# A graph-transformer layer on one core: four small loads and a zero fill change queues, one search changes its place

## The chip, the cores and the metric

The kernel runs on one core of a Trainium2 chip. The metric is the device time of one execution in microseconds (us). Three executions before the change took 3199.55, 3211.59 and 3214.26 us; the median is 3211.59.

## The reference

x has 6250 rows (graph nodes) of 512 features. 100,000 edges (src, dst), sorted by dst, join them. The layer computes, after a layer norm xn of x:

```python
feat_src, feat_dst, feat_v = xn @ W_src + b_src, xn @ W_dst + b_dst, xn @ W_val + b_val   # 8 heads of 64
el, er = (feat_src * attn_l).sum(-1), (feat_dst * attn_r).sum(-1)
e = leaky_relu(el[src] + er[dst], 0.2)
a = softmax of e over the edges of one dst
gnn = segment_sum(feat_v[src] * a, dst)
mix = linear attention of xn (random features, exp), times Wo
x1 = x + gnn + mix
gates = layernorm(x1) @ gate_w          # 8 experts, Sinkhorn with 8 rounds, top 781 rows of each expert
out = x1 + (rows routed to their experts, written back and divided by count + 1)
```

## The kernel before

Nodes are laid out as 125 partitions times 50 rows. A group is two rows of every partition, 250 nodes, so there are 25 groups (G). NXI = 6 buffers hold the loaded groups.

**Stage 1, layer norm and logits.** SyncE (SP) loads x group by group (`load_x`, L377) and stores the source logits (`store_el`, L383). VectorE (DVE) takes the statistics of group g+1 (`stats`, L1206) and then normalizes group g (`norm`, L1213, L1216). ScalarE (ACT) gives the standard deviation (L965), TensorE (PE) transposes (L651) and ACT copies the columns to `xnT_all` (L969). PE multiplies them with the folded logit weights and turns the result back, ACT copies it (L976, L980). After group 1 DVE folds the weights once (`fold_logit_weights`, L1220 to L1229), for which it waits for all six loads on `elr_params`. A buffer of x is loaded anew when PE has transposed its group (`xn_transposed`).

**First edges.** GpSimd (POOL) looks up for each of the 50 rows a block of dst indices (L531, 50 indirect DMAs, each for 125 nodes). DVE counts in them how many are below the node (`first_edge`, L1182, L1183): the first 25 columns behind 18 groups, the other 25 behind the last group. `all_edges` adds them up and raises `row_ready` to 2. `first_row` then needs one column moved by a partition (`tb`, L411, an SP DMA) and ends ahead of a memset (L1262) for which PE waits at the start of stage 2 (`dve_misc`).

**Stage 2, projections.** PE works through 25 groups with the weights w_k, w_vg, w_v and w_q that SP loads at its start (L396 to L404), on columns that SP copies from `xnT_all` to `xT` in two buffers (`load_xT`, L417). Values go to DRAM (`store_val`, L423).

**POOL's stream.** When all logits are stored (`el_written`) and the indices src_i are there (`idx_loaded`), POOL issues 800 gathers of logits (`gather_logits`, L545) in 13 blocks, from block 12 down to block 0; between block 8 and block 7 stand a gather of 16 heads (L552) and 50 scatters to `er_starts` (L558), which SP has filled with zeros before (L405). Then come 800 gathers of values (L587), the first of which waits until PE has turned every block (`seg_t_psum`, L802).

**Stage 3 and the softmax.** The attention output, then segment maxima by scans on DVE (L1368), and a loop over the blocks 12 to 0 (L1384 to L1389) that consumes each block of logits as PE turns it. **Stage 4** multiplies and sums the gathered values; a ring holds 32 tiles. **Stage 5** is routing and experts.

At its start ACT issues seven loads, of indices for the search and of the logit parameters (L949 to L954), then src_i (L955), dst_i (L956), gw (the gate weights, L958) and smi (16 chunk heads, L959), and only then its first deviation.

Of the kernel before, what the change touches and what calls it, by code (L numbers as in the profile page):

```python
# [14 lines left out]
P = 125  # L15
# [4 lines left out]
G = N // GT  # L20
C = H // 2
NCH = 16
# [121 lines left out]
def gps_layer(nc, x, srcT, dstT, dst, W_src, b_src, W_dst, b_dst, W_val, b_val, attn_l, attn_r,  # L144
              Wq, Wk, Wv, Wo, omega_q, omega_k, gate_w, experts, out):
    ctx = ExitStack()
    with ctx:
# [222 lines left out]
        def _(sp_):  # L370
# [16 lines left out]
            with nc.allow_non_contiguous_dma(reason="32-byte rows"):  # L387
                for g in range(G):
                    if g + NXI < G:
                        load_x(g + NXI)  # L390
                    if g >= LOGLAG + 1:
                        store_el(g - LOGLAG - 1)
                for g in range(G - LOGLAG - 1, G):
                    store_el(g)
                eng.wait_ge(S["welr_ready"], 1)
                eng.dma_start(w_k, Wk.rearrange(wv4, p=128)).then_inc(S["proj_params"], 16)  # L396
                eng.dma_start(w_vg, W_val.rearrange(wv4, p=128)).then_inc(S["val_params"], 16)
                eng.dma_start(w_v, Wv.rearrange(wv4, p=128)).then_inc(S["proj_params"], 16)
                eng.wait_ge(S["consts_ready"], 2)
                for o_, m_ in ((omk, omega_k), (omq, omega_q)):  # L400
                    for r in range(2):
                        eng.dma_start(o_[F * r:F * r + F, F * r:F * r + F], m_).then_inc(S["omega_params"], 16)
                eng.dma_start(bval[:, :], b_val.partition_broadcast(P)).then_inc(S["val_params"], 16)
                eng.dma_start(w_q, Wq.rearrange(wv4, p=128)).then_inc(S["proj_params"], 16)  # L404
                eng.dma_start(er_starts.rearrange("(p a r) h -> p a (r h)", p=P, a=16),  # L405
                              blank.unsqueeze(1).to_broadcast([P, 16, 400])).then_inc(S["er_zeroed"], 16)


            eng.wait_ge(S["row_ready"], 2)
# [4 lines left out]
            def load_xT(g, b, used):  # L414
                if used is not None:
                    eng.wait_ge(S["v_psum"], used)
                eng.dma_start(xT[b], xnT_all[:, :, bass.ds(g * GT, GT)]).then_inc(xT_loaded[b], 16)  # L417
# [5 lines left out]
                    eng.dma_start(tile_rows(val_tab, 2 * g + j), vout[:, j, :]).then_inc(val_written[j], 16)  # L423

            load_xT(0, 0, None)
            def trip(i):
                load_xT(2 * i + 1, 1, 4 * i)
                store_val(2 * i, 0)
                load_xT(2 * i + 2, 0, 4 * i + 2)
                store_val(2 * i + 1, 1)  # L430
# [70 lines left out]
        def _(eng):  # L501
# [28 lines left out]
            for t in range(T):  # L530
                eng.indirect_dma_start(out=look[:, P * t:P * t + P].bitcast(INT32), out_offset=None, in_=dst.rearrange("(a b) -> a b", b=P),  # L531
                                       in_offset=bass.IndirectOffsetOnAxis(ap=slot_g[:, t:t + 1], axis=0))\
                    .then_inc(S["looked_up_a" if t < HALF else "looked_up_b"], 16)

            eng.wait_ge(S["row_ready"], 2)
            eng.wait_ge(S["el_written"], 16 * G)
            eng.wait_ge(S["idx_loaded"], 32)

            def gather_logits(k):
                if k + 2 < NB:  # L540
# [7 lines left out]
            for k in range(NB - 1, NB - 1 - EARLY, -1):  # L548
                gather_logits(k)

            eng.wait_ge(S["heads_in"], 32)
            eng.indirect_dma_start(out=sm[0:NCH, 0, :], out_offset=None, in_=er_tab[:, :],  # L552
                                   in_offset=bass.IndirectOffsetOnAxis(ap=smi[0:NCH, 0, 0:1], axis=0)).then_inc(S["chunk_er"], 16)
            eng.wait_ge(S["er_zeroed"], 16)
# [72 lines left out]
        def _(pe):  # L627
# [65 lines left out]

            pe.wait_ge(S["val_params"], 32)
            pe.wait_ge(S["proj_params"], 48)
            pe.wait_ge(S["omega_params"], 80)
            pe.wait_ge(S["elr_ready"], G)
            pe.wait_ge(S["dve_misc"], 1)

# [138 lines left out]

            pe.wait_ge(S["hi_ready"], 1)
            pe.wait_ge(S["weights_kept"], NB)  # L840
            zb16 = zrow.bitcast(BF16)

            def block_sums(c, lo, hi):
# [100 lines left out]
        def _(act):  # L944
# [7 lines left out]
            for d_, a_ in ((s_al, attn_l.rearrange("h f -> (h f)")), (s_ar, attn_r.rearrange("h f -> (h f)")),  # L952
                           (s_bs, b_src), (s_bd, b_dst)):
                act.dma_start(d_, a_.partition_broadcast(128)).then_inc(S["elr_params"], 16)  # L954
            act.dma_start(src_i[:, :], srcT).then_inc(S["idx_loaded"], 16)  # L955
            act.dma_start(dst_i[:, :], dstT).then_inc(S["idx_loaded"], 16)  # L956
            with nc.allow_non_contiguous_dma(reason="small"):
                act.dma_start(gw[:, :, :], gate_w.rearrange("o (k p) e -> p (o k) e", p=128)).then_inc(S["omega_params"], 16)  # L958
                act.dma_start(smi[0:NCH, 0, 0:1], dst.rearrange("(c r) -> c r", c=NCH)[:, 0:1]).then_inc(S["heads_in"], 16)  # L959

            act.wait_ge(S["consts_ready"], 2)

# [191 lines left out]
        def _(v):  # L1154
# [22 lines left out]
            def first_edge(lo, hi, sem_):  # L1177
                v.wait_ge(sem_, 16 * (hi - lo))
                n_ = hi - lo
                l3 = look[:, P * lo:P * hi].rearrange("p (t n) -> p t n", n=P)  # L1180
                i3 = look[:, P * lo:P * hi].bitcast(INT32).rearrange("p (t n) -> p t n", n=P)
                st.done(v.tensor_tensor(out=l3, in0=i3, in1=node[:, lo:hi].unsqueeze(2).to_broadcast([P, n_, P]), op=ALU.is_lt))  # L1182
                st.done(v.tensor_reduce(out=tmp[:, lo:hi], in_=l3, axis=AX.X, op=ALU.add))  # L1183
# [62 lines left out]
            first_tile()  # L1246
            stats(0, 0, 0)
            trip(0)
            st.n -= 3 * NXI
            with v.Fori(1, G // NXI - 1) as i:  # L1250
                trip(i)
            st.end(G // NXI - 1)
            first_edge(0, HALF, S["looked_up_a"])
            trip(G // NXI - 1)
            norm(G - 1, 0)
            first_edge(HALF, T, S["looked_up_b"])
            all_edges()
# [52 lines left out]
                v.tensor_copy(kvb[h_, :, h_], kv4[h_, :, h_]).then_inc(S["kvb_ready"], 4)  # L1310
            v.wait_ge(S["dve_misc"], 2 * C + 1)

            v.wait_ge(S["idx_loaded"], 32)
            v.wait_ge(S["er_started"], 16 * T)
            v.wait_ge(S["heads_in"], 32)
            v.tensor_scalar(negdst[:, :], dst_i[:, :], -1.0, None, ALU.mult).then_inc(S["negdst_ready"], 1)

            def divide(g, b):
# [345 lines left out]
```

## Time and profile before

| | |
|---|---|
| median of 3 runs | 3211.59 us (3199.55 to 3214.26) |
| the profiled execution | 3214.74 us, its span 3212.9 us |
| PE busy | 2574.7 us (80%) |
| POOL busy | 2233.1 us (70%) |
| DVE busy | 1614.5 us (50%) |
| ACT busy | 993.4 us (31%) |
| chain that ended last, by engine | PE 48%, DMA 18%, DVE 12%, POOL 9%, issue 9% |
| HBM read and written | 286.69 MB and 55.25 MB |

The page gives the busy time of each engine over the span. The chain follows the work that ended last back from step to step. A row of the timeline has the start, the duration, the engine, the line and what was written from what, and in brackets how long the engine was idle before it and what ended that. ACTq, SPq and POOLq are the engines' instruction queues; a DMA issue stands there for as long as the queue was held by it.

### The profile page before, as it was taken

The page shows a single profiled execution, that of the slowest core. Times are in us where ns is not written, and L with a number is a line of the kernel's source. Part 1 is how long each engine was busy: PE and PEld are TensorE (multiplying, and loading weights), DVE is VectorE, ACT ScalarE, POOL GpSimd, SP SyncE. Part 2 cuts the span into 40 slices and gives each one's busy share as a digit, 9 for nine tenths or more (in the row PEclk, how much of TensorE's full clock was granted, in tenths as well). Part 3 has the DMA queues.
Part 4 walks back from the last instruction along what each step waited for, and adds up shares of the span by engine and source line. Part 5 has one row for each costly group of instructions (what it writes and reads, how often), then busy time and mean ns, then how long its engine had stood idle before and what let it go on. Part 6 is the DMA issues. An engine that isn't in the chain of part 4 may idle for free.

```text
span 3212.9 us, 47573 instructions
## 1 busy us (share of the span) xinstructions
PE 2574.7 (80%) x10455; PEld 1791.2 (56%) x10456; DVE 1614.5 (50%) x2925; ACT 993.4 (31%) x2564; POOL 2233.1 (70%) x1846
## 2 busy tenths in 40 slices
PE   4749999999999978884586677788888888934998
PEld 2427776667766754442354455566666766723443
DVE  5702222222222248888854555555666666767332
ACT  1302222222222210002354454454555556500111
POOL 7187777777777777787777777777777777600454
PEclk9969999999999999996699998987999899855999
DMA  4341111111111123331466667767777777630111
GB/s 151 109 111 39 29 29 29 31 30 29 29 29 33 28 76 99 100 99 34 135 172 173 175 182 179 184 183 184 189 192 192 194 190 194 185 111 0 44 51 38
DMA packets 276651, 342.28 MB, mean 107 GB/s; under 512 B 164904, under 2 KB 184079, under 8 KB 276469
## 3 DMA queue, kind: packets, MB, share of 16 engines
q0 software_dynamic: 218592, 227.11, 30.7%
q1 hardware_dynamic: 52189, 97.76, 9.3%
q10 hardware_dynamic: 5812, 16.77, 1.6%
q8 instruction: 21, 0.34, 0.0%
q14 instruction: 37, 0.30, 0.0%
HBM read 286.69 MB, written 55.25 MB: 106 GB/s over the span
## 4 chain that ended last, share of the span: by engine, by line
PE 48%; DMA 18%; DVE 12%; POOL 9%; issue 9%; DVEq 2%; ACTq 1%; SPq 0%; ACT 0%; POOLq 0%
PE ps L633 47%; DMA R<-val_tab,src_i 9%; POOL R L587 9%; DMA work<-in_x_dram 5%; DMA xm_tab<-work 3%; DMA tb<-tb 1%; DVE work L1322 1%; DVE R L1438 1%; DVE work L1532 1%; PE ps L920 1%; DVEq L1438 1%; DVE R L1387 0%; DVEq L241 0%; DVE R L1419 0%; DVE R L1368 0%
## 5 line engine op out<-in xcount | busy, mean ns | idle before, releaser
L633 PE MATMUL ps<-R,work 125*125 (+3 forms) x5240 | 1668.3, 473 | 254.3 <-DVE R L1438 202.5
L633 PEld LDWEIGHTS ps<-R,work 125*125 125x125 f32 (+2 forms) x5240 | 993.9, 197 | 833.9 <-issue 693.5
L545 POOL DMA_INDIRECT R<-el_tab,src_i x800 | 1004.4, 1255 | 340.6 <-issue 340.6
L587 POOL DMA_INDIRECT R<-val_tab,src_i x800 | 984.3, 1230 | 287.5 <-issue 208.7
L1438 DVE TENSOR_TENSOR R<-R,ps (+1 forms) x800 | 520.6, 692 | 139.0 <-DVE ps L1427 131.4
L1096 ACT ACTIVATE work<-work 125x125 f32<-125x125 f32 x900 | 277.8, 309 | 498.1 <-PE ps L633 472.6
L633 PE MATMUL ps<-work,R 128*128 128x250 f32 x1600 | 358.7, 383 | 49.1 <-DVE work L1262 49.1
L1093 ACT ACTIVATE work<-work,negdst 125x125 f32<-125x125 f32 x900 | 353.5, 393 | 65.7 <-issue 37.5
L633 PEld LDWEIGHTS ps<-work,R 128*128 128x128 f32 x1600 | 308.3, 194 | 86.1 <-issue 49.1
L1427 DVE COPY ps<-R (+1 forms) x401 | 69.9, 175 | 296.4 <-POOLq L593 224.5
L1274 DVE TENSOR_TENSOR R<-ps,R 125x512 f32<-125x512 f32 x50 | 34.6, 692 | 354.4 <-PE ps L633 354.4
L611 POOL DMA_INDIRECT R<-out_dram,work x56 | 55.7, 995 | 199.9 <-DVEq L1605 183.1
L1322 DVE RECIPROCAL work<-ps 128x1000 f32<-128x1000 f32 x25 | 160.1, 6402 | 15.2 <-PE ps L633 15.1
L633 PE MATMUL ps<-R 128*128 (+6 forms) x524 | 129.0, 393 | 28.0 <-DVEq L1601 14.4
L1149 ACT ACTIVATE work<-ps 128x448 f32<-128x448 f32 x56 | 30.4, 544 | 336.1 <-PE ps L920 336.1
L633 PEld LDWEIGHTS ps<-R 128*128 128x128 f32 (+3 forms) x524 | 81.0, 161 | 74.5 <-issue 33.9
L620 POOL DMA_INDIRECT out_dram<-R,work x56 | 54.1, 965 | 96.6 <-DVE R L1621 96.6
L1621 DVE SCALAR_TENSOR_TENSOR R<-ps,work,R 112x512 f32<-112x512 f32 x56 | 42.0, 751 | 148.3 <-PE ps L633 148.3
L1281 DVE TENSOR_SCALAR work<-ps 125x512 f32<-125x512 f32 x50 | 34.6, 692 | 157.1 <-PE ps L633 157.1
L1013 ACT ACTIVATE work<-ps 125x512 f32<-125x512 f32 x50 | 29.9, 597 | 246.5 <-PE ps L633 246.5
L633 PE MATMUL ps<-work 125*128 125x129 f32 (+1 forms) x500 | 74.2, 287 | 38.9 <-issue 38.9
L633 PE MATMUL ps<-omk,work 128*125 128x128 f32 x400 | 87.1, 309 | 21.4 <-DVE work L1282 21.4
(251 smaller groups left out, 2164.8 us busy)
## 6 DMA issues: line engine op xcount, KB each, us to landing
work<-in_x_dram SPq DMA_DIRECT2D x50, 500.0 KB
R<-el_tab,src_i POOLq DMA_INDIRECT x800
R<-val_tab,src_i POOLq DMA_INDIRECT x800, 5.8
val_tab<-R SPq DMA_DIRECT2D x50, 253.9 KB
work<-R SPq DMA_DIRECT2D x25, 500.0 KB, 3.5
xm_tab<-work ACTq DMA_DIRECT2D x25, 500.0 KB
work<-xm_tab SPq DMA_DIRECT2D x50, 250.0 KB
out_dram<-R SPq DMA_DIRECT2D x50, 250.0 KB
```

The costliest lines, as they stand in the source:

```text
L545: eng.indirect_dma_start(out=ELP[:, g, c, :], out_offset=None, in_=el_tab[:, :], in_offset=bass.IndirectOffsetOnAxis(ap=src_i[:, t:t + 1], ...
L587: eng.indirect_dma_start(out=ring[:, slot, :], out_offset=None, in_=val_tab[:, :], in_offset=bass.IndirectOffsetOnAxis(ap=src_i[:, 2 * u + ...
L611: eng.indirect_dma_start(out=xs[q], out_offset=None, in_=out[:, :], in_offset=bass.IndirectOffsetOnAxis(ap=xs_tok[:, n:n + 1], axis=0), bo ...
L620: eng.indirect_dma_start(out=out[:, :], out_offset=bass.IndirectOffsetOnAxis(ap=xs_tok[:, n:n + 1], axis=0), in_=ys[q], in_offset=None, bo ...
L633: return pe.matmul(o, l, r, start=start, stop=stop)
L1093: fn(absd[s][0:P, :], iota_f[0:P, :], ACT.Abs, bias=negdst[:, bass.ds(2 * u + s, 1)]).then_inc(S["act_step"], 1)
L1096: fn(onehot[s][0:P, :], absd[s][0:P, :], ACT.Relu, scale=-1.0, bias=1.0).then_inc(S["onehot_ready"], 1)
L1274: v.tensor_tensor(out=vout4[:, j, :, 0:F], in0=ps[0:P, 2, :].rearrange("p (h f) -> p h f", h=H), in1=bval.rearrange("p (h f) -> p h f", h= ...
L1322: st.done(v.reciprocal(rq.rearrange("p (b n) -> p b n", b=2), two(2 * b)))
L1427: v.tensor_copy(weights2[:, bass.ds(u % WPAIRS, 1), :].rearrange("p a h -> p (a h)"), EW2[:, bass.ds(u, 1), :].rearrange("p a h -> p (a h) ...
L1438: v.tensor_tensor(out=r3, in0=r3, in1=w_, op=ALU.mult).then_inc(S["msg_ready"], 1)
L1621: v.scalar_tensor_tensor(out=ys[m % NX], in0=ps[0:SLOT, 6 + m % 2, :], scalar=of_slot(2, n), in1=x_, op0=ALU.mult, op1=ALU.add).then_inc(S ...
```

## The change

Five things move:

- The loads of gw, smi and dst_i go from ACT's queue to SP's, behind the first `load_xT` of stage 2.
- The zero fill of `er_starts` goes on SP's queue from ahead of the column move and of the first `load_xT` to behind it and behind these three loads.
- The load of src_i goes from ACT's queue to POOL's, behind the 50 lookups.
- The first half of the search (`first_edge`) is done behind 12 groups, not 18.
- The waits follow: `omega_params` counts 64, not 80; `heads_in` counts 64 (gw, smi, dst_i and the er table), not 32, and PE waits for it ahead of stage 4; `idx_loaded` counts 16.

```diff
@@ SyncE
                 eng.dma_start(w_q, Wq.rearrange(wv4, p=128)).then_inc(S["proj_params"], 16)
-                eng.dma_start(er_starts.rearrange("(p a r) h -> p a (r h)", p=P, a=16),
-                              blank.unsqueeze(1).to_broadcast([P, 16, 400])).then_inc(S["er_zeroed"], 16)
...
             load_xT(0, 0, None)
+            with nc.allow_non_contiguous_dma(reason="small"):
+                eng.dma_start(gw[:, :, :], gate_w.rearrange("o (k p) e -> p (o k) e", p=128)).then_inc(S["heads_in"], 16)
+                eng.dma_start(smi[0:NCH, 0, 0:1], dst.rearrange("(c r) -> c r", c=NCH)[:, 0:1]).then_inc(S["heads_in"], 16)
+                eng.dma_start(dst_i[:, :], dstT).then_inc(S["heads_in"], 16)
+                eng.dma_start(er_starts.rearrange("(p a r) h -> p a (r h)", p=P, a=16),
+                              blank.unsqueeze(1).to_broadcast([P, 16, 400])).then_inc(S["er_zeroed"], 16)
@@ GpSimd
+            eng.dma_start(src_i[:, :], srcT).then_inc(S["idx_loaded"], 16)
             eng.wait_ge(S["row_ready"], 2)
             eng.wait_ge(S["el_written"], 16 * G)
-            eng.wait_ge(S["idx_loaded"], 32)
+            eng.wait_ge(S["idx_loaded"], 16)
...
-            eng.wait_ge(S["heads_in"], 32)
+            eng.wait_ge(S["heads_in"], 64)
@@ TensorE
-            pe.wait_ge(S["omega_params"], 80)
+            pe.wait_ge(S["omega_params"], 64)
...
             pe.wait_ge(S["weights_kept"], NB)
+            pe.wait_ge(S["heads_in"], 64)
@@ ScalarE
-            act.dma_start(src_i[:, :], srcT).then_inc(S["idx_loaded"], 16)
-            act.dma_start(dst_i[:, :], dstT).then_inc(S["idx_loaded"], 16)
-            with nc.allow_non_contiguous_dma(reason="small"):
-                act.dma_start(gw[:, :, :], gate_w.rearrange("o (k p) e -> p (o k) e", p=128)).then_inc(S["omega_params"], 16)
-                act.dma_start(smi[0:NCH, 0, 0:1], dst.rearrange("(c r) -> c r", c=NCH)[:, 0:1]).then_inc(S["heads_in"], 16)
@@ VectorE
             trip(0)
-            st.n -= 3 * NXI
-            with v.Fori(1, G // NXI - 1) as i:
+            trip(1)
+            first_edge(0, HALF, S["looked_up_a"])
+            st.n -= 2 * 3 * NXI
+            with v.Fori(2, G // NXI) as i:
                 trip(i)
-            st.end(G // NXI - 1)
-            first_edge(0, HALF, S["looked_up_a"])
-            trip(G // NXI - 1)
+            st.end(G // NXI)
             norm(G - 1, 0)
...
-            v.wait_ge(S["idx_loaded"], 32)
             v.wait_ge(S["er_started"], 16 * T)
-            v.wait_ge(S["heads_in"], 32)
+            v.wait_ge(S["heads_in"], 64)
```

## Rows read from the trace of the kernel before

**Rows 1.** Page, costliest groups: POOL's two streams (busy, mean ns, idle before them)

```profile
L545 POOL DMA_INDIRECT R<-el_tab,src_i x800 | 1004.4, 1255 | 340.6 <-issue 340.6
L587 POOL DMA_INDIRECT R<-val_tab,src_i x800 | 984.3, 1230 | 287.5 <-issue 208.7
```

**Rows 2.** Timeline of POOL at the ends of its two streams

```profile
159.26 1.21 POOL L545 DMA_INDIRECT R<-el_tab,src_i  x1 [60.81 <-issue]
...
1499.12 1.25 POOL L545 DMA_INDIRECT R<-el_tab,src_i  x1 [0.30 <-issue]
...
1521.84 1.21 POOL L545 DMA_INDIRECT R<-el_tab,src_i  x1 [0.30 <-issue]
...
1533.67 1.66 POOL L587 DMA_INDIRECT R<-val_tab,src_i  x1 [8.61 <-issue]
...
1586.02 1.21 POOL L587 DMA_INDIRECT R<-val_tab,src_i  x1 [1.28 <-PE ps L633]
```

**Rows 3.** Timeline of ACT's queue at the start

```profile
5.75 0.63 ACTq L954 DMA_DIRECT2D R<-in_L_gnn_b_dst_dram  x1
6.41 8.05 ACTq L955 DMA_DIRECT2D src_i<-in_srcT_dram  x1
14.48 6.91 ACTq L956 DMA_DIRECT2D dst_i<-in_dstT_dram  x1
...
28.48 9.97 ACTq L959 DMA_DIRECT2D smi<-in_dst_dram  x1
```

**Rows 4.** Timeline of DVE in stage 1

```profile
40.16 0.17 DVE L1213 RECIPROCAL work<-work 125x2 f32<-125x2 f32 x1 [18.29 <-ACT work L965]
...
44.85 2.28 DVE L1222 TENSOR_TENSOR R<-R 128x2048 f32<-128x2048 f32 x1
...
113.29 0.70 DVE L1206 BATCH_NORM_STATS2 work<-work 125x6 f32<-125x512 f32 x1 [1.00 <-DMA work<-in_x_dram]
...
120.32 3.41 DVE L1182 TENSOR_TENSOR R<-R,noff 125x3125 f32<-125x3125 int32 x1
...
143.22 0.68 DVE L1206 BATCH_NORM_STATS2 work<-work 125x6 f32<-125x512 f32 x1
...
148.32 0.17 DVE L1213 RECIPROCAL work<-work 125x2 f32<-125x2 f32 x1 [1.91 <-ACT work L965]
```

**Rows 5.** DMA issues: KB each, us from issue to landing (single ones)

```profile
R<-in_L_mix_Wq_dram SPq DMA_DIRECT2D x1, 1024.0 KB, 14.0
...
R<-in_L_gnn_b_dst_dram ACTq DMA_DIRECT2D x1, 256.0 KB, 31.1
...
gw<-in_L_ffn_gate_w_dram ACTq DMA_DIRECT2D x1, 16.0 KB, 38.5
...
sm<-er_tab,smi POOLq DMA_INDIRECT x1, 2.3
```

**Rows 6.** Stretches of stage 1: busy of each engine, clock, DMA share, GB/s

```profile
66.00:98.00 32.00, 28.68 (x153) 15.71 (x153) 23.52 (x58) 15.29 (x33) 25.89 (x21) 0.95 0.46 146
101.00:139.00 38.00, 26.14 (x137) 14.72 (x136) 29.51 (x62) 13.39 (x31) 0.00 (x0) 0.91 0.33 127
```

**Rows 7.** Timeline of SP's queue between stages 1 and 2

```profile
162.16 1.13 SPq L404 DMA_DIRECT2D R<-in_L_mix_Wq_dram  x1
...
165.34 30.38 SPq L411 DMA_DIRECT2D tb<-tb  x1
```

**Rows 8.** Timeline of DVE and PE, start of stage 2 and of its second group

```profile
203.92 0.16 DVE L1196 TENSOR_TENSOR tb<-tb 125x1 f32<-125x1 f32 x1 [42.61 <-DMA tb<-tb]
...
205.76 0.76 PE L633 MATMUL ps<-work,R 128*128 128x250 f32 x1 [49.08 <-DVE work L1262]
...
245.71 4.60 PE L633 MATMUL ps<-work,R 128*128 128x250 f32 x21
```

**Rows 9.** Timeline of PE and DVE at the last block of logits

```profile
1531.55 1.10 PE L802 MATMUL ps<-ident,R 125*128 125x125 f32 x4 [2.35 <-DVE R L1384]
...
1537.70 0.68 DVE L1384 TENSOR_TENSOR R<-R,ps 128x500 f32<-128x500 f32 x1
```

## The prediction, made before the changed kernel ran

> **What bounds the kernel now.** I read the page's busy line first: PE 80%, POOL 70% of the span. PE's share is an average, so I went to the chain of waits. It runs through DMA and issue in stage 1, through one DMA of 0.5 KB (`tb`) between stages 1 and 2, through PE in stage 2, DMA in stage 3, DVE in the softmax, and in stage 4 through POOL's gathers and their DMAs. The chain does not show that POOL has its own, nearly unbroken line below it. That stands in the costliest groups [rows 1]: the 800 gathers of logits are busy for 1004.4 us and idle for 340.6 us, and all of that idle time ends by "issue", so no engine ever makes them wait once they run; the 800 gathers of values are busy for 984.3 us. The reader should see two places where POOL does wait [rows 2]: 60.81 us ahead of the first gather of logits (159.26), and 8.61 us between the streams (1533.67). The last gather of logits is issued at 1521.84, only 10 us before PE turns that block (1531.55) and 16 us before DVE takes it (1537.70) [rows 9]. So whatever PE gains ahead of that place is worth no more than these few us, plus what POOL's first gather gains.
>
> **Stage 1, start.** ACT spends 6.41 to 38.45 us on four issues that the change removes from it [rows 3]; DVE stands 18.29 us for ACT's first deviation and normalizes at 40.16 [rows 4]. Without them ACT is free at 6.38, DVE normalizes at about 22, and the next thing late is the parameter load for the fold: b_dst, issued at 5.75, lands 31.1 us later, at 36.9 [rows 3, 5]. It stands ahead of the four loads in its queue, so I leave its landing where it is. The fold starts at 44.85 now [rows 4]; it moves by 44.85 - 36.9 = 8.0 us, and with it all loads of x from group 8 on.
>
> From there the loads of x are the bound: DVE waits for them (1.00 us at 113.29) [rows 4]. While the lookups run the DMAs move 146 GB/s, and 21 lookups of 62.5 KB (125 rows of 125 indices) in 32 us are 41 of it, so x gets 105; afterwards it is 127 [rows 6]. The lookups end at 159.26 - 60.81 = 98.45 in both kernels, so 8.0 us of head start at the lower rate are worth 8.0 x 105/127 = 6.6 us at the end of the stream.
>
> src_i then travels inside that stream instead of before it: 390.6 KB. The trace has no plain load on POOL's queue. Ends: nothing (other engines carry it), or 0.4 MB at 127 GB/s = 3.1 us (the same ones carry it, as the share of 0.33 means that 5.3 of 16 carry x [rows 6]). I take 2.0. POOL itself pays one issue of some 1.5 us in its 60.81 us of idle time; if that cover were gone it would cost those 1.5 us.
>
> The Trainium skill, DMA: Bandwidth & Descriptors, "Why a DMA increments its semaphore by 16 and not by 1", says that a transfer uses the largest number of engines up to 16 that divides its slowest dimension (5 for 125 partitions, which the share of 0.33 bears out), but that some direct copies from GpSimd get all 16. By that exception src_i would cost 5/16 of 3.1, 1.0 us, and the sum would be 1 us better; no row here shows it.
>
> **Stage 1, first search.** `first_edge` is two passes of 3.41 us and small gaps, 6.9 us. Today they lie at 120.32 behind 18 groups; DVE is behind the stream from there on, has no wait for x at group 24 (143.22) and pays 1.91 us for ACT ahead of its last group (148.32) [rows 4]. Behind 12 groups, at about 86 us, the pass lies in a stretch in which DVE waits for x anyway. A load of 512,000 bytes takes 4 us at 127 GB/s; of six buffers three or more are in flight, 12 us, against a pause of 6.9, so I see no gap in the stream (if there were one, it would cost up to 6.9). Worth: the 1.91, up to 1 of lag, and about 1 in the PE and ACT work behind the last group, which no longer starts with a backlog. I take 3.9 to 4.1; bounds 0 and 5.
>
> So the logits are stored and POOL's first gather starts earlier by 6.6 - 2.0 + 4.1 = 8.7 us (bounds 2 and 12): at 150.6, not 159.26.
>
> **Stages 1 to 2.** SP issues `tb` at 165.34 behind the zero fill of 3125 KB, and its queue is held for 30.38 us [rows 7]; DVE waits 42.61 us for it, and PE 49.08 us for the memset behind it, till 205.76 [rows 8]. With the fill behind the columns, the last weight is late next: w_q lands at 162.16 + 14.0 = 176.2 now [rows 5, 7], 167.5 then. `tb` and the columns follow it (nothing to 4 us, I take 2.0, the landing of a small transfer being 2.3 [rows 5]), and DVE's rest is 205.76 - 203.92 = 1.8. PE starts at 171.3 and gains 34.4 us (bounds 28 and 38). All that stays in SP's queue behind the first columns (gw, smi, dst_i, the zero fill) is ahead of the second columns, which PE needs 245.71 - 205.76 = 40.0 us after its start, at 211.3. The fill takes 203.92 - 176.2 = 27.7 us, dst_i 3.1, gw and smi with their few KB perhaps 1, the columns 2: 205. They fit, with 6 us to spare. The waits on `heads_in` guard things that stage 4 and POOL's 289th issue need, hundreds of us later, and cost nothing.
>
> **Where the gain of PE ends.** 34.4 us earlier, DVE's loop would take block 0 at 1503.3. POOL's last gather of logits is issued at 1521.84 - 8.7 + 1.9 = 1515.0. The 1.9 is new: DVE's loop slows POOL's issues beside it; 14 of them take 1523.05 - 1499.12 = 23.9 us and 0.3 of gap [rows 2], 24.2, where 14 x 1.51 would be 21.2, that is 0.43 for each of 7 blocks. The loop now lies beside the gathers for 11.5 blocks: 4.5 more, 1.9 us. So PE waits for POOL: landing 2.3 (the one gather of heads [rows 5]; bounds 2 and 4.5), 0.2 and the four transposes 1.10 [rows 9], then POOL's restart, now 1533.67 - 1532.65 = 1.0. The first gather of values comes 4.6 us behind the issue of the last one of logits, not 11.83: 7.2 us gained. DVE takes block 0 at 1518.7; 15.4 of PE's 34.4 us are lost in this wait.
>
> **The sum.** POOL's second stream starts 8.7 - 1.9 + 7.2 = 14.0 us earlier. Its wait of 1.28 us for the ring at 1586.02, and a smaller one behind it, go too, since PE comes 5 us earlier still: 1.3. From there POOL sets the pace, and stages 4 and 5 are unchanged: 15.3 us. The profiled execution took 3214.74 us, so it would take 3199.4. It stands 3.15 us above the median of 3211.59; from the median the sum gives 3196.3. I take 3198 between them.
>
> **The rivals.**
>
> *Smaller.* The head start is lost: b_dst lands later, or the pause at 86 us opens a gap in the loads of x. Then 6.6 (or 6.9) go from the sum: 8.7 us remain, 3206. For it: the pause is 6.9 us, and b_dst waited 31.1 us for 256 KB beside x. Against: b_dst's place in its queue is the same, and the stream has loads in flight. The Trainium skill, DMA: Bandwidth & Descriptors, "Issuing engines are not separate DMA queues", speaks for this one: starting DMAs from several engines saves only the time to start them, which it calls usually small. By it the first loads' move brings almost nothing and the time would be near 3206; on ACT that time was 32 us here [rows 3], so the trace does not agree that it is small. Chance 0.20.
>
> *Larger.* PE's side sets the end, not POOL's: the whole 34.4 us arrive, 3180.3. For it: PE waits 49.08 us for something that goes away, and stage 2 is PE's. It needs POOL's 800 gathers to take 19 us less than now. Against: their idle time ends by "issue" alone [rows 1], so nothing in the change speeds them. Chance 0.12.
>
> *Slower.* SP's new convoy holds the second columns. gw took 38.5 us to land for 16 KB [rows 5], and dst_i, gw and smi held ACT's queue from 14.48 to 38.45, 24.0 us [rows 3]. If both repeat on SP: 171.3 + 24.0 + 38.5 + 27.7 = 261.5 for the second columns. PE then stands 50 us ahead of its second group, and stage 2 ends 16 us later than now: 3230. It decides as soon as the second columns land behind 245.71, the start of the second group now. For it: these rows. Against: gw stood behind src_i and dst_i beside x then, and now the queue ahead is empty. Chance 0.06.
>
> **How the numbers follow.** The forecast has 0.62, with a range of its own of 3190 to 3205. The others have 0.20, 0.12 and 0.06. The range of 3183 to 3211 leaves out most of the larger and the slower case. About 0.5%, 16 us, is what a measurement of this kernel can tell from no change: faster means below 3195.5. The forecast lies 2.5 us above that line; I give 0.28 of its 0.62 to the faster side, and all of the larger case: 0.40. Same: 0.34 and 0.20, 0.54. Slower: 0.06.
>
> **What would show it.** ACT's first deviation near 20 us; the fold near 37; the first search near 86 with DVE's wait for x behind it gone for some groups only; the first gather of logits near 150.6; PE's stage 2 near 171 and its second group 40 us later without a wait for columns; DVE idle for some 15 us ahead of block 0 of its loop, with PE's last turn following POOL's last gather by 2 to 3 us; the first gather of values near 1519.7. It is wrong if POOL's first gather is later than 157, if PE waits for columns at its second group, or if DVE's loop ends without a wait.

## The result, and the profile after

| | before | after |
|---|---|---|
| median, us (29 runs each) | 3211.28 | 3196.67 |
| lowest to highest, us | 3199.55 to 3223.45 | 3186.61 to 3213.07 |
| ratio, with its 95% interval | | 0.9956 (0.9945 to 0.9967) |
| the profiled execution, us (span) | 3214.74 (3212.9) | 3182.47 (3180.1) |

The change makes the kernel 14 us faster by the ratio (0.0044 x 3211), 14.6 by the medians: below the 0.5% that the prediction set as its bound for "faster", and 1.3 us from the predicted 3198. The two profiled executions differ by 32 us, more than twice that. One execution of either kernel lies up to 16 us from its median, so the size of the gain is read from the medians, and from the traces only where things happen.

The timeline of GpSimd (POOL) in the changed kernel, at its first gather of logits, beside VectorE's long scan, at its last gather of logits and its first gather of values (start, duration, engine, line, operation, idle time before it and what ended it):

```profile
150.75 1.25 POOL L551 DMA_INDIRECT R<-el_tab,src_i  x1 [47.73 <-DMA el_tab<-negdst]
...
1441.54 16.43 POOL L551 DMA_INDIRECT R<-el_tab,src_i  x1 [0.31 <-issue]
1458.27 4.20 POOL L551 DMA_INDIRECT R<-el_tab,src_i  x1 [0.30 <-issue]
...
1514.72 1.20 POOL L551 DMA_INDIRECT R<-el_tab,src_i  x1 [0.30 <-issue]
...
1519.60 1.58 POOL L593 DMA_INDIRECT R<-val_tab,src_i  x1 [1.67 <-issue]
```

These answer to [rows 2]: the first gather 8.5 us earlier, the last one 7.1, the first gather of values 14.07; POOL's 8.61 us of idle time between its streams have become 1.67.

The timeline of VectorE (DVE) in stage 1 and at the end of it:

```profile
21.81 0.14 DVE L1215 RECIPROCAL work<-work 125x2 f32<-125x2 f32 x1
...
36.35 2.29 DVE L1224 TENSOR_TENSOR R<-R 128x2048 f32<-128x2048 f32 x1 [9.14 <-DMA R<-in_L_gnn_b_dst_dram]
...
83.95 3.41 DVE L1184 TENSOR_TENSOR R<-R,noff 125x3125 f32<-125x3125 int32 x1
...
111.85 0.69 DVE L1208 BATCH_NORM_STATS2 work<-work 125x6 f32<-125x512 f32 x1 [2.79 <-DMA work<-in_x_dram]
...
136.53 0.69 DVE L1208 BATCH_NORM_STATS2 work<-work 125x6 f32<-125x512 f32 x1 [0.99 <-DMA work<-in_x_dram]
...
168.51 0.16 DVE L1198 TENSOR_TENSOR tb<-tb 125x1 f32<-125x1 f32 x1 [15.68 <-DMA tb<-tb]
```

Against [rows 4]: the wait of 18.29 us for ScalarE is gone and the fold runs 8.5 us earlier, released by the load of b_dst; the first search stands at 83.95; DVE waits for x up to the last group, where it was behind before. The wait for `tb` is 15.68 us, not 42.61 [rows 8].

SyncE's queue between the stages, against [rows 7]:

```profile
153.69 1.55 SPq L404 DMA_DIRECT2D R<-in_L_mix_Wq_dram  x1
155.29 2.15 SPq L409 DMA_DIRECT2D tb<-tb  x1
157.49 1.93 SPq L415 DMA_DIRECT2D work<-R  x1
...
165.80 2.09 SPq L428 DMA_DIRECT2D er_starts<-R  x1
167.94 25.24 SPq L415 DMA_DIRECT2D work<-R  x1
```

The instruction behind the zero fill is still held, now for 25.24 us, but it is the load of the second columns. TensorE's (PE) timeline shows that this costs nothing, for the second group starts 39.7 us behind the first, with no wait:

```profile
170.29 8.68 PE L639 MATMUL ps<-work,R 128*128 128x250 f32 x32 [22.10 <-DMA work<-R]
...
209.96 4.39 PE L639 MATMUL ps<-work,R 128*128 128x250 f32 x20
```

PE is 35.5 us earlier than in [rows 8]. What becomes of it stands in one line of DVE's timeline, at block 0 of its pass over the logits; in [rows 9] that instruction had no wait:

```profile
1518.68 0.68 DVE L1385 TENSOR_TENSOR R<-R,ps 128x500 f32<-128x500 f32 x1 [17.37 <-PE ps L808]
```

That row names PE; what PE waited for there stands in its own timeline. In [rows 9] it was DVE, for 2.35 us, and now it is POOL's last gather of logits:

```profile
1517.50 1.07 PE L808 MATMUL ps<-ident,R 125*128 125x125 f32 x4 [24.65 <-DMA R<-el_tab,src_i]
```

The page's chain of waits says the same for the whole program (shares of the span by engine, then by line):

```profile
POOL 41%; PE 18%; issue 16%; DMA 14%; DVE 8%; DVEq 3%; ACTq 0%; ACT 0%; POOLq 0%; SPq 0%
POOL R L551 32%; PE ps L639 17%; DMA R<-val_tab,src_i 11%; POOL R L593 8%; POOL er_starts L564 2%; DMA work<-in_x_dram 1%; DMA R<-in_L_gnn_b_dst_dram 1%; DVEq L241 1%; DVEq L1439 1%; DVE R L1439 1%; DVE work L1533 1%; PE ps L927 1%; DVE R L1420 0%; DVE R L1476 0%; DVE work L1479 0%
```

Before, PE had 48% of that chain and POOL 9%. The work is the same; which of two streams is the later one has changed.

### The profile page after: what moved, and what is told of

Read it like the earlier page. It is cut to its first block, busy times and chain, and to the rows that moved or that the text cites. A ratio compares the mean times of both kernels' runs of the same rounds, so it can differ in the third digit from the quotient of the medians.

```text
span 3180.1 us, 47571 instructions
## 1 busy us (share of the span) xinstructions
PE 2562.0 (81%) x10455; PEld 1778.7 (56%) x10456; DVE 1611.4 (51%) x2925; ACT 993.6 (31%) x2564; POOL 2230.3 (70%) x1847
## 4 chain that ended last, share of the span: by engine, by line
POOL 41%; PE 18%; issue 16%; DMA 14%; DVE 8%; DVEq 3%; ACTq 0%; ACT 0%; POOLq 0%; SPq 0%
POOL R L551 32%; PE ps L639 17%; DMA R<-val_tab,src_i 11%; POOL R L593 8%; POOL er_starts L564 2%; DMA work<-in_x_dram 1%; DMA R<-in_L_gnn_b_dst_dram 1%; DVEq L241 1%; DVEq L1439 1%; DVE R L1439 1%; DVE work L1533 1%; PE ps L927 1%; DVE R L1420 0%; DVE R L1476 0%; DVE work L1479 0%
## 5 line engine op out<-in xcount | busy, mean ns | idle before, releaser
L639 PEld LDWEIGHTS ps<-R,work 125*125 125x125 f32 (+2 forms) x5240 | 981.5, 195 | 833.1 <-issue 704.4
L1323 DVE RECIPROCAL work<-ps 128x1000 f32<-128x1000 f32 x25 | 160.0, 6402 | 14.4 <-PE ps L639 14.3
L1151 ACT ACTIVATE work<-ps 128x448 f32<-128x448 f32 x56 | 30.5, 544 | 336.2 <-PE ps L927 336.2
```

The costliest lines, as they stand in the source:

```text
L639: return pe.matmul(o, l, r, start=start, stop=stop)
L1323: st.done(v.reciprocal(rq.rearrange("p (b n) -> p b n", b=2), two(2 * b)))
```

## The experiments

**The theory.** Two streams meet at the first gather of values: POOL's 800 gathers of logits on one side, PE's groups with DVE's pass behind them on the other. The later one sets the time. In the kernel before PE's side was later, by 7 and 15 us in its two profiles (POOL's idle time there above the 1.67 of the changed kernel); in the changed one POOL's is, and all that PE gains beyond it is lost in DVE's wait for block 0. **Rivals:** PE's side sets the end in both; or the moved loads and the moved search bring nothing, since the same DMA engines carry the same bytes.

The measure is the start of the first gather of values, because whole times scatter by more than most parts are worth. POOL's idle time ahead of it tells which side was later: 1.5 to 1.8 us where POOL was (its last gather lands, PE turns it, POOL restarts), more where it stood waiting. All runs together; two kernels that stand again are further profiles of them, and the ratios are to the kernel before:

| kernel | first gather of logits | PE, stage 2 | last gather of logits | idle | first gather of values | ratio (95%) |
|---|---|---|---|---|---|---|
| before | 159.26 | 205.76 | 1521.84 | 8.61 | 1533.67 | |
| before, again | 157.21 | 203.72 | 1515.37 | 17.01 | 1536.02 | |
| zero fill alone | 157.91 | 177.16 | 1526.54 | 1.67 | 1531.43 | 1.0003 (0.9986 to 1.0019) |
| loads alone | 154.13 | 201.23 | 1510.63 | 18.97 | 1532.80 | 0.9979 (0.9964 to 0.9995) |
| after, fill in front | 151.39 | 198.54 | 1507.26 | 17.03 | 1527.93 | 0.9980 (0.9964 to 0.9995) |
| after | 150.75 | 170.29 | 1514.72 | 1.67 | 1519.60 | 0.9956 (0.9945 to 0.9967) |
| after, again | 151.59 | 171.04 | 1516.88 | 1.77 | 1521.86 | 0.9957 (0.9941 to 0.9973) |
| after, third | 150.65 | 170.21 | 1513.14 | 1.55 | 1517.89 | |
| after, PE delayed | 151.04 | 170.47 | 1509.68 | 6.71 | 1520.02 | 0.9955 (0.9939 to 0.9970) |
| after, scan cut | 150.58 | 169.85 | 1511.36 | 1.59 | 1516.16 | 0.9924 (0.9904 to 0.9944) |
| after, scan cut, passes coarse | 151.49 | 170.92 | 1499.69 | 2.54 | 1505.43 | 0.9918 (0.9895 to 0.9942) |
| before, scan cut | 158.45 | 205.69 | 1503.28 | 32.51 | 1539.01 | 1.0050 (1.0030 to 1.0070) |

### The zero fill alone

```diff
-                eng.dma_start(er_starts...)        # ahead of tb and the first columns
             load_xT(0, 0, None)
+                eng.dma_start(er_starts...)
```

> The kernel before, with the zero fill alone issued behind the first load of columns; the four small loads and the search stay where they were. The measure is the start of the first gather of value rows in the trace (before: 1533.67 us; after: 1519.60), since whole times scatter by more than the parts are worth. Theory (GpSimd's stream of logits gathers sets the end of stages 2 and 3, and what TensorE gains beyond it is lost in VectorE's wait for block 0): TensorE's stage 2 starts about 25 us earlier than before, its second group no longer waits for columns, but the first logits gather stays at 159.3, so the first value gather comes only 6 to 7 us earlier, near 1527, and VectorE waits some 15 to 20 us for block 0. Rival (TensorE sets the end): the first value gather comes about 25 us earlier, near 1508.

Measured: PE starts 28.6 us earlier than before (177.16), and POOL's timeline has

```profile
157.91 1.21 POOL L546 DMA_INDIRECT R<-el_tab,src_i  x1 [58.93 <-issue]
...
1526.54 1.21 POOL L546 DMA_INDIRECT R<-el_tab,src_i  x1 [0.30 <-issue]
...
1531.43 1.58 POOL L588 DMA_INDIRECT R<-val_tab,src_i  x1 [1.67 <-issue]
```

So POOL's side is now the later one, and of 28.6 us 2.2 arrive; DVE waits 18.96 us for block 0. The rival's 1508 falls. The theory's 1527 is missed too: the last gather of logits comes 4.7 us later than before, though the first came 1.4 earlier. Where these 6 us went stands in the last section. In the time the fill's move alone shows nothing.

### The loads alone

The four small loads moved as in the change, the fill and the search where they were.

> The kernel before, with the four small loads moved (three to SyncE behind the first load of columns, one to GpSimd behind its lookups); zero fill and search stay where they were. Theory: the fold of the logit weights comes about 8.5 us earlier (near 36), the whole of stage 1 ends 5 to 7 us earlier, so the first logits gather starts near 154 (before 159.3) and TensorE's second group, which still waits behind the zero fill, near 239 (before 245.7); the first value gather comes 5 to 7 us earlier, near 1528. Rival (the same DMA engines carry the same bytes, so a load on another queue brings nothing): fold and first gather move by less than 2 us, first value gather at 1532 to 1534.

Measured, DVE's fold, then POOL:

```profile
37.22 2.29 DVE L1224 TENSOR_TENSOR R<-R 128x2048 f32<-128x2048 f32 x1 [9.11 <-DMA R<-in_L_gnn_b_dst_dram]
```

```profile
154.13 1.24 POOL L551 DMA_INDIRECT R<-el_tab,src_i  x1 [54.68 <-DMA el_tab<-negdst]
...
1510.63 1.20 POOL L551 DMA_INDIRECT R<-el_tab,src_i  x1 [0.30 <-issue]
...
1532.80 1.66 POOL L593 DMA_INDIRECT R<-val_tab,src_i  x1 [18.97 <-issue]
```

Fold and first gather come as the theory said; so the loads' move brings 4 to 5 us at the end of stage 1, and there the rival that it brings nothing falls. At the first gather of values it does not: 1532.80 lies within the rival's 1532 to 1534, and the theory's 1528 is missed. PE's side is still the later one (POOL waits 18.97 us), and of PE's 4.5 us only 0.9 are left there: from PE's start to DVE's long scan it is 1275.2 us here (201.23 to 1476.46) and 1271.6 before, a scatter of stages 2 and 3 that later runs show too. In the time 0.9979 is 6.7 us, with an interval from 1.6 to 11.6.

### TensorE delayed by 21 us

```diff
-                for c in range(C):
-                    for k in range(KC):
-                        last = mm(chunk(0, c, 0, GT), w_k..., xT[b]..., k == 0, k == KC - 1)
+                for rep in range(4 if isinstance(g, int) and g == 0 else 1):
+                    for c in range(C):
+                        for k in range(KC):
+                            last = mm(chunk(0, c, 0, GT), w_k..., xT[b]..., k == 0, k == KC - 1)
```

> The changed kernel, with the first group's 16 key matmuls of stage 2 done four times over (into the same place, the last one counts): about 48 matmuls more, some 13 us by the 8.68 us of 32, ahead of all else that TensorE does in stage 2. Theory (GpSimd's gathers set the end): the first value gather stays at 1519 to 1521 us, and VectorE's wait for block 0 shrinks from 17.4 us to about 4; the time is that of the changed kernel. Rival (TensorE's side sets the end): the first value gather and the time come 13 us later, near 1532.

The trace has 96 matmul records more, so the ballast weighs 29.97 - 8.68 = 21.3 us, not 13. Its line in PE's timeline, and POOL's:

```profile
170.47 29.97 PE L639 MATMUL ps<-work,R 128*128 128x250 f32 x128 [22.00 <-DMA work<-R]
```

```profile
1509.68 1.63 POOL L551 DMA_INDIRECT R<-el_tab,src_i  x1 [0.30 <-issue]
...
1520.02 1.66 POOL L593 DMA_INDIRECT R<-val_tab,src_i  x1 [6.71 <-issue]
```

Twenty-one us of additional work in front of everything that PE does in stages 2 and 3, and the first gather of values stands where three profiles of the changed kernel have it (1517.89 to 1521.86); the time is the same (0.9955 and 0.9956). PE's side is now just the later one (6.71 us of idle time in POOL, no wait of DVE at block 0): the ballast used up the 17 to 24 us of cover. That the start is the same to the us is partly chance: POOL's last gather comes 5.0 us earlier than in the first profile of the changed kernel (1509.68 against 1514.72), and POOL then stands some 5 us for PE (6.71 against 1.67). Against 21.3 us this is little, for by the rival the first gather of values would stand near 1541. This settles it against the rival that PE sets the end in the changed kernel.

### VectorE's scan cut, on the changed kernel

```diff
-            st.done(v.tensor_tensor_scan(out=scan_x, data0=scan_p[:, 0:CL], data1=scan_m, initial=0.0, ...))
+            for k in range(NB):
+                lo, hi = columns(k)
+                st.done(v.tensor_tensor_scan(out=scan_x[:, lo:hi], data0=scan_p[:, lo:hi], data1=scan_m[:, lo:hi],
+                                             initial=scan_x[:, lo - 1:lo] if k else 0.0, ...))
...
```

The two passes over 6250 columns behind it are cut into the same 13 pieces.

> The changed kernel, with VectorE's scan over 6250 columns and the two passes over 6250 columns behind it cut into 13 pieces of 500 each. In the changed kernel one gather of GpSimd lasts 16.43 us beside the scan and the next 4.20 us, against 1.20 us otherwise. Theory (GpSimd's stream sets the end, and the uncut scan holds it): gathers go on between the pieces at 1.5 to 2.5 us each, the last logits gather comes 10 to 15 us earlier (near 1502 instead of 1514.7), the first value gather near 1507, the time 10 to 14 us below the changed kernel's. Rival (the scan does not hold GpSimd, or TensorE's side sets the end): the long gathers or the first value gather at 1518 to 1522 stay.

The uncut scan and the first of the two passes in the changed kernel, in DVE's timeline:

```profile
1441.00 13.18 DVE L1369 TENSOR_TENSOR_SCAN R<-R 128x6250 f32<-128x6250 f32 x1
1454.21 3.42 DVE L1371 TENSOR_SCALAR R<-R 128x6250 f32<-128x6250 f32 x1
```

Measured with the cut, POOL beside the first pieces:

```profile
1447.44 2.08 POOL L551 DMA_INDIRECT R<-el_tab,src_i  x1 [0.30 <-issue]
1449.82 1.20 POOL L551 DMA_INDIRECT R<-el_tab,src_i  x1 [0.30 <-issue]
1451.32 2.09 POOL L551 DMA_INDIRECT R<-el_tab,src_i  x1 [0.30 <-issue]
```

and the pieces in DVE's timeline, 30.5 us where the uncut three took 13.18 + 3.42 + 3.48 = 20.1:

```profile
1443.42 16.21 DVE L1374 TENSOR_TENSOR_SCAN R<-R 128x500 f32<-128x500 f32 x13
1459.67 7.22 DVE L1378 TENSOR_SCALAR R<-R 128x500 f32<-128x500 f32 x13
...
1467.18 7.09 DVE L1383 TENSOR_SCALAR R<-R,work 128x500 f32<-128x500 f32 x13
```

No gather is longer than 2.1 us there. POOL's stream has a gap about every 66 DMAs (the expectations call it a ring gap; the last section has more). From the gap ahead of the scan to the first gather of values it is 150.1 us (1366.09 to 1516.16) instead of 164.5 (1355.10 to 1519.60): 14.4 us, as expected. In this one profile the gaps before it had cost POOL 10 us more than in the first of the changed kernel, so the first gather of values is only 3.4 us earlier, and the expectation of 1507 is missed; the time, over 6 runs, is 10 us below the changed kernel's (0.9924 against 0.9956).

The Trainium skill, SBUF — State Buffer, "SBUF: two separate sides", says that VectorE and GpSimd share one pair of ports as an exclusive lock: of a GpSimd instruction and a VectorE instruction in a two-port mode or with two SBUF inputs (the latter only against a GpSimd instruction that reads SBUF), the one that starts first keeps it for its whole length. The trace agrees in kind: the scan reads two arrays, and the gather that began 0.54 us into it, uncut, ended behind the scan and the pass after it, at 1457.97, and with pieces of 1.25 us it is never held for more than one.

### The same cut on the kernel before

> The kernel before, with the same cut of VectorE's scan and its two passes into 13 pieces. The pieces took VectorE 30.5 us where the uncut ones took 20.1, so they cost it 10.4 us. Theory (in the kernel before TensorE's and VectorE's side is the later one, GpSimd stood idle 8.61 us ahead of the first value gather): the long gather is gone here too, but the first value gather comes 8 to 11 us LATER than before, near 1543, GpSimd's idle time ahead of it grows from 8.6 to 25 us or more, and the time is 8 to 11 us above the kernel before's. Rival (the held gather costs the kernel its 15 us wherever it stands): first value gather 10 to 15 us earlier, near 1521.

```profile
1503.28 1.21 POOL L545 DMA_INDIRECT R<-el_tab,src_i  x1 [0.30 <-issue]
...
1539.01 1.66 POOL L587 DMA_INDIRECT R<-val_tab,src_i  x1 [32.51 <-issue]
```

POOL ends its stream 18.6 us earlier than before, and the kernel is slower, by 16 us (1.0050; interval 9.6 to 22.5): POOL stands 32.51 us. In the trace the first gather of values is 5.3 us later than in the first profile of before and 3.0 than in the second; the expected 8 to 11 lie between this and the 16 of the times. The traced execution (3206.85) was the fastest of seven, and where the rest of the 16 us lies it does not show. The same edit is worth 10 us on the changed kernel and costs 16 on the one before; what differs between the two is which stream is later, and POOL's 32.51 us of idle time shows which it is here.

### The fill back in front, in the changed kernel

> The changed kernel, with the zero fill alone back in its old place, ahead of the tail edges' copy and of the first columns. Theory (the first value gather waits for the later of two streams, GpSimd's logits gathers and TensorE's groups with VectorE's pass behind them; each part of the change moves one or both): GpSimd's first logits gather stays near 150.7, TensorE's stage 2 starts near 198 (about 3.4 us before the 201.23 of the run with the loads alone, for the search), TensorE's side sets the end, GpSimd stands idle some 15 to 20 us ahead of the first value gather, and that comes near 1529 (1526 to 1531), 7 to 11 us later than in the changed kernel; the time is 5 to 9 us above the changed kernel's. Rival (the parts add up, and the fill's is the 2.2 us it brought alone): first value gather at 1521 to 1523.

```profile
1507.26 1.63 POOL L551 DMA_INDIRECT R<-el_tab,src_i  x1 [0.30 <-issue]
...
1527.93 1.66 POOL L593 DMA_INDIRECT R<-val_tab,src_i  x1 [17.03 <-issue]
```

As the theory had it: PE starts at 198.54, its side is the later one, the first gather of values comes 8.3 us later than in the changed kernel, and the time is 0.9980, 7.7 us above it (the two intervals just overlap). Alone the fill's move brought nothing that can be measured; on top of loads and search it brings these 8 us. The parts do not add up, since each moves another side.

This kernel and the one with the loads alone differ by the search only, so the pair also prices the search: first gather of logits 2.7 us earlier (154.13 to 151.39), PE 2.7 (201.23 to 198.54), first gather of values 4.9; the times are the same (0.9979 and 0.9980).

### The scan in pieces, the passes coarse

The cut version again, with each of the two passes in 3 pieces.

> The changed kernel, with the scan in 13 pieces as in the run with the cut scan, but the two passes behind it in 3 pieces each, which gives VectorE back some 6 us (7.22 and 7.09 us there, 3.42 and 3.48 uncut) and holds a gather by 1.2 us at most. Theory (both streams are within 1 us of one another in the cut version, VectorE's unhindered pass would have reached block 0 at 1514.2 there): VectorE's side comes near 1508, the first value gather near 1512, or between 1508 and 1516 by how long GpSimd's ring gaps are; the time equals the cut version's or is up to 5 us below it. Rival (VectorE's added time costs nothing there): no change against the cut version.

```profile
1499.69 1.20 POOL L551 DMA_INDIRECT R<-el_tab,src_i  x1 [0.30 <-issue]
...
1505.43 1.66 POOL L593 DMA_INDIRECT R<-val_tab,src_i  x1 [2.54 <-issue]
```

The first gather of values comes earlier than the 1508 to 1516 expected; POOL's last gather is 15.0 us earlier than the changed kernel's, and DVE takes block 0 at 1509.46 without a wait: the two sides are now within 1 us of each other. Median 3180.48 against 3194.38 for the changed kernel beside it; 0.9918 of the kernel before, 26 us. It is the fastest of all; against the finer cut (0.9924) the difference is inside the intervals.

### Further profiles of both kernels

> The changed kernel once more, for a second profile of it. The first profile's 800 value gathers took 1244.5 us from first to last start, those of the kernel before 1262.0, of four variants that differ from them only ahead of that stage 1250.6, 1257.9, 1259.1 and 1264.2. Theory (that length scatters from one execution to the next and owes nothing to the change): 1245 to 1264 here, and a whole time of 3187 to 3207; the first value gather at 1517 to 1526. Rival (the change shortens the stage by 17 us): again 1243 to 1247.

> The kernel before once more, for a second profile. Its first profile's value gathers took 1262.0 us from first to last start, two profiles of the changed kernel 1244.5 and 1245.1. Theory (that length scatters by chance, over 1244 to 1264): anything in that band, with an even chance below 1255; the first value gather at 1530 to 1537. Rival (the kernel before is 17 us slower in that stage): 1259 to 1265.

> The changed kernel a third time. Theory (chance): 1244 to 1264 us for the value gathers, with an even chance above 1250; the ring gap near 1149 is again 8 to 10 us, since it lies inside stage 3's transfers here (8.88 and 9.25 so far, 2.27 in the kernel before where that gap lies ahead of them); first value gather 1518 to 1523. Rival (the stage is shorter in the changed kernel): 1243 to 1247.

The first gather of values fell where expected, the third time by 0.1 us below (1517.89 for 1518). DVE's line shows the theory once more, without an edit: in the second profile of the changed kernel DVE's scan began 4.6 us earlier than in the first (1436.41 against 1441.00), and its wait for block 0 is longer instead:

```profile
1520.93 0.68 DVE L1385 TENSOR_TENSOR R<-R,ps 128x500 f32<-128x500 f32 x1 [24.20 <-PE ps L808]
```

On the length of the value gathers, first to last start, the runs do not decide: 1262.0 and 1271.8 us before, 1244.5, 1245.1 and 1253.6 after, 1250.6 to 1264.2 in the other variants. The second profile of the changed kernel met the rival (1245.1), the third did not (1253.6); the second of the kernel before (1271.8) lay above both bands, the theory's and the rival's. If the stage were some 15 us shorter in the changed kernel, the medians would have to differ by 30; they differ by 14.6, and the first gather of values accounts for all of that. What makes the stage's length in profiled executions stays open.

## Why the prediction held, and which of its terms did not

The mechanism is the one that was written down: POOL sets the end, PE's gain beyond it ends in DVE's wait (15.4 predicted, 17.37, 24.20 and 17.24 measured), and stages 4 and 5 keep their length as far as the times can tell. On the pair of profiles it was made for, the steps came out close: fold 36.35 (37), first search 83.95 (86), first gather of logits 150.75 (150.6), PE 170.29 (171.3), last gather of logits 1514.72 (1515.0), first gather of values 1519.60 (1519.7).

Part of that is luck, as the further profiles show. By the means of two profiles before and three after:

- **POOL's head start**, 8.7 predicted: 158.24 - 151.00 = 7.2. The profile before that I had was the latest of four with loads and search in their old places (157.21 to 159.26, mean 158.2). The parts: the loads 158.2 - 154.13 = 4.1 (4.6 predicted), the search, from there to the mean of seven profiles with both, 151.1, 3.1 (4.1 predicted). No run takes the two terms of the loads apart (6.6 for the fold, 2.0 for src_i). One reading behind them missed: the lookups end at 100.95 to 103.13 in the three profiles, not at 98.45 as before, as the moved search now holds one of them (last section). At the prediction's rates of 105 and 127 GB/s these 4 us are worth 0.7, an estimate.
- **What POOL loses on the way**, 1.9 predicted: the stream from first to last gather takes 1360.4 us before and 1363.9 after, 3.5. I had priced only the longer company of DVE's loop, and that part held: 31 to 35 gathers lie beside the loop instead of 9 to 14, which costs about 2 us (1.35 to 1.46 us each beside the loop, 1.22 to 1.23 ahead of it). Two parts were missing. The recurring gaps sum to 45.8 us instead of 40.4, 5.4 more. The gathers apart from the loop became 3 to 4 us shorter in sum, where the prediction had "nothing in the change speeds them".
- **The restart**, 7.2 predicted: 16.2 us from the last gather of logits to the first of values before, 4.9 after, 11.4. I had read POOL's idle time between its streams from one execution, 8.61 us; in the next it was 17.01, because two streams of over 1300 us that each scatter by some us end there. This is the term that was mis-sized most.

Together 7.2 - 3.5 + 11.4 = 15.1 us where 14.0 stood; the misses cancel. The last term, 1.3 us for POOL's wait for the ring, came as predicted: two profiles before have it (1.28 and 1.26), none of the three after.

**The rivals.** The prediction worked out the rivals from the profiled execution, and its own number from between that and the median. From the median "smaller" is 3203, within the forecast's range, so the time alone would not have told those two apart; the trace does. "Smaller" (the head start is lost) fell: fold and first gather moved. The Trainium skill, DMA: Bandwidth & Descriptors, "Issuing engines are not separate DMA queues", by which this rival stood, calls the time saved by issuing elsewhere usually small beside the transfer itself; here the four issues held ScalarE's queue for 32 us [rows 3], and without them the first gather of logits came 4.1 us earlier. "Larger" fell with the delayed PE. "Slower" fell with the second group's start at 209.96 without a wait: the small loads held SyncE from 159.46 to 165.75, 6 us and not the 24 they held ScalarE for beside the loads of x.

## What to carry to other kernels

Where two streams meet, measure which one is later and by how much, in more than one execution, before pricing a gain in either: the idle time at the meeting place is the bound, and it scatters by as much as both streams do. A part that measures nothing alone can be worth its price once the other side has moved, and an edit can change its sign with the order of the two. After such a change the next thing to look at is the other stream: here one long VectorE instruction that held GpSimd; cutting it brought 12 us on top of the change's 14.

## What the runs showed of the hardware

**POOL's gaps grow where transfers run.** POOL's stream has 13 gaps, one about every 66 indirect DMAs. Most are 2.3 us; the one near 1150 us was 2.27 before, 8.88, 9.25 and 9.14 in three profiles of the changed kernel, and 3.24 with PE delayed. Before, in POOL's timeline:

```profile
1153.99 1.21 POOL L545 DMA_INDIRECT R<-el_tab,src_i  x1 [2.27 <-issue]
```

the changed kernel:

```profile
1148.88 1.20 POOL L551 DMA_INDIRECT R<-el_tab,src_i  x1 [8.88 <-issue]
```

the changed kernel with PE delayed:

```profile
1146.30 1.20 POOL L551 DMA_INDIRECT R<-el_tab,src_i  x1 [3.24 <-issue]
```

The windows that end at these three gaps (busy time of PE, its weight loads, DVE, ACT and POOL, granted clock, share of the DMA engines, GB/s), before:

```profile
1144.50:1153.90 9.40, 9.40 (x39) 7.04 (x38) 2.33 (x6) 2.63 (x4) 6.00 (x5) 1.00 0.08 3
```

after:

```profile
1139.50:1148.80 9.30, 5.75 (x21) 3.51 (x19) 3.23 (x1) 2.91 (x3) 0.50 (x1) 0.99 0.35 133
```

and with PE delayed:

```profile
1136.90:1146.20 9.30, 8.57 (x33) 4.57 (x32) 0.69 (x1) 2.40 (x3) 4.94 (x5) 1.00 0.17 31
```

With PE 25 us or more earlier, stage 3's transfers have begun when that gap comes, 133 GB/s instead of 3. It is not this gap alone: of the 156 gaps in the twelve profiles, 58 have less than 20 GB/s on the queues other than POOL's in the 9.3 us before the next gather, and none of these lasts over 2.8 us; 24 have 90 GB/s or more, and 21 of these last 3.7 us or longer. What POOL waits for in a gap the runs do not show. The 13 gaps sum to 38.5 to 42.8 us in the six profiles with PE late or delayed (mean 40.9), and to 44.9 to 54.8 in the six with PE early (mean 47.5). That is 6.6 us more by these means, 5.4 between the profiles of the two kernels alone (40.4 and 45.8). Delaying PE gave this back: its run has POOL's last gather 3.5 to 7.2 us earlier than the three profiles of the changed kernel. Here the fill's move alone lost most of its gain: its 13 gaps sum to 46.2 us, those of before to 42.2, and its gathers are busy for 2.5 us more (1006.9 and 1004.4), with 32 of them beside DVE's loop instead of 14.

**A long DVE instruction can hold POOL for its whole length.** Beside the scan and the first pass one gather lasts 15.49 to 16.81 us in each of the nine profiles with the uncut scan, 2.1 at most beside its 13 pieces and 2.7 beside the passes in 3 pieces. Two instructions back to back, 30 ns apart, held it as one.

The moved search does the same to a lookup, which the prediction did not price. Its first pass over 3125 columns (83.95 to 87.36 in the changed kernel) now lies beside the lookups, and POOL's timeline has there

```profile
84.69 3.76 POOL L536 DMA_INDIRECT R<-in_dst_dram,slot_g  x1 [0.30 <-issue]
```

In each of the seven profiles with the moved search one lookup is held, for 3.35 to 4.32 us. The second pass, a reduction with one input (87.40 to 90.81), holds none: lookups take 1.21 us beside it. Here it costs nothing directly, since POOL stands idle for over 47 us behind its lookups.

**The gathers became a little shorter** wherever src_i comes over POOL's queue. For the gathers of values, the page's row with the loads alone (busy, mean ns, idle before):

```profile
L593 POOL DMA_INDIRECT R<-val_tab,src_i x800 | 979.3, 1224 | 305.1 <-issue 206.1
```

and with the fill alone:

```profile
L588 POOL DMA_INDIRECT R<-val_tab,src_i x800 | 984.7, 1231 | 277.2 <-issue 193.1
```

Against [rows 1] (1230 ns) that is 6 ns for each gather, and eight profiles stand against four without an overlap. The 800 gathers of logits show it too where PE is late and the scan uncut: busy for 998.6 and 999.9 us with src_i on POOL's queue, 1004.4 and 1004.0 in the two profiles of before. The runs do not show why.
